# A delta-rule attention layer: other order of transposes and gates, another place for one wait, and scaled keys on ScalarE

### What does this kernel compute?

```python
mixed_qkv = silu(causal_conv(einsum('bsh,ch->bcs', x, Wqkv), conv_w))   # 4 taps
q, k = l2norm(query) / sqrt(128), l2norm(key)
def step(state, inp):
    q_t, k_t, v_t, g_t, b_t = inp
    state = state * exp(g_t)
    delta = (v_t - einsum('bhkv,bhk->bhv', state, k_t)) * b_t
    state = state + k_t * delta
    return state, einsum('bhkv,bhk->bhv', state, q_t)
core = core * rsqrt(mean(core * core) + EPS) * norm_w * silu(z)
out = einsum('bsv,hv->bsh', core.reshape(...), Wout)
x = layernorm(x + out)
x = layernorm(x + einsum('bsi,oi->bso', x, weight * scale) + bias)
```

### What was edited?

TensorE no longer waits for `blocks_out` (the inverted blocks placed in `tu`) ahead of the product `p_y`, but behind it, ahead of the quarters that read `tu`. The transposes of keys and queries (`p_qkt`) come ahead of the product `p_py`, and those of the values (`p_vt`) ahead of the second quarters (`p_sq`). ScalarE takes the tanh of keys and queries and the copy `uf` earlier, squares the transposed keys ahead of the copies `nn`, and makes the scaled keys `kd` in four activations ahead of the scaling of the output `os`; VectorE made them before in one product. VectorE has the gates, the convolution steps, the addition of the state's part, the new state and `mp` in another order.

```diff
...
 
                 if do3:
                     pe.wait_ge(d_mp, 4 * m1)
+                    pe.wait_ge(a_kd, m1)
                     pe.wait_ge(a_on, m3 + 1)
                 project(4 if do3 else 6, 1, p_q)
                 if do3:
...
                     pe.wait_ge(a_xt, m3 + 1)
                     pe.wait_ge(a_xl, m3 + 1)
                 else:
-                    wait(pe, d_kd, m1)
+                    wait(pe, a_kd, m1)
                 project(9, 2, p_v0)
                 pe.wait_ge(d_cvk, m1 + 1)
                 project(10, 3, p_v1)
...
                     pe.wait_ge(d_dl, 4 * (m3 + 1))
                     pe.wait_ge(a_xo, m3 + 1)
                     pe.wait_ge(a_vt, U * m1)
-                    pe.wait_ge(blocks_out, 16 * NBLK * (m2 + 1))
                     pe.wait_ge(zeroed, 16 * NBLK * (m2 + 1))
                     pe.wait_ge(d_og, m3 + 1)
                     units(11, p_y, lambda u: uf[:, u, 0:P], lambda u: dl[:, u])
 
                 if do2:
                     pe.wait_ge(in_x, 16)
+                    pe.wait_ge(blocks_out, 16 * NBLK * (m2 + 1))
                     if not steady:
-                        pe.wait_ge(blocks_out, 16 * NBLK * (m2 + 1))
                         pe.wait_ge(zeroed, 16 * NBLK * (m2 + 1))
                     quarters(5, 0, p_n, (lambda u, h: mp[h, r2, u, 0, h], lambda u, h: tu[h, e2, 0, u]),
                              (lambda u, h: tu[h, e2, 0, u], lambda u, h: mp[h, r2, u, 0, h]))
-
-                if do3:
-                    pe.wait_ge(a_y, m3 + 1)
-                    units(14, p_py, lambda u: mp[:, r3, u, 1, :], lambda u: ys[:, u])
 
                 pe.wait_ge(d_cv0, m1 + 1)
                 pe.wait_ge(d_kq, m1 + 1)
...
                 last.then_inc(p_qkt, 1)
 
                 if do3:
+                    pe.wait_ge(a_y, m3 + 1)
+                    units(14, p_py, lambda u: mp[:, r3, u, 1, :], lambda u: ys[:, u])
+
+                if do3:
                     unless_last(pe, loop, r, lambda: units(15, p_up, lambda u: kd[:, r3, u], lambda u: ys[:, u]))
 
                 if do3:
...
                     last = nc.tensor.matmul(bank(20, NB, 2 * P)[:, b], kq[:, r1, b, 0, :],
                                             kq[:, r1, b].rearrange("p n i -> p (n i)"), start=True, stop=True)
                 last.then_inc(p_kk, 1)
-
-                if do2:
-                    pe.wait_ge(in_x, 16)
-                    pe.wait_ge(a_n, m2 + 1)
-                    quarters(0, 5, p_sq, (lambda u, h: nn[h, 0, u], lambda u, h: tu[h, e2, 1, u]),
-                             (lambda u, h: nn[h, 1, u], lambda u, h: nn[h, 0, u]))
 
                 pe.wait_ge(d_v, m1 + 1)
                 if not steady:
...
                 for u in range(U):
                     last = nc.tensor.transpose(bank(19, U, P)[:, u], vch[:, u // NV, u % NV, :], ident)
                 last.then_inc(p_vt, 1)
+
+                if do2:
+                    pe.wait_ge(in_x, 16)
+                    pe.wait_ge(a_n, m2 + 1)
+                    quarters(0, 5, p_sq, (lambda u, h: nn[h, 0, u], lambda u, h: tu[h, e2, 1, u]),
+                             (lambda u, h: nn[h, 1, u], lambda u, h: nn[h, 0, u]))
 
             def to_channels(m):
 
...
                         last = nc.scalar.activation(wx[low, NV * n:NV * (n + 1)], by_unit(ps[6][h, 0:NV * HB]), ACT.Copy, scale=-1.0)
                     last.then_inc(a_w, 1)
                 tap0(2, cv[:, :, 0, :], 9, p_v0, d_v)
+                act.wait_ge(d_cvk, m1 + 1)
+                act.wait_ge(d_cvq, m1 + 1)
+                nc.scalar.activation(kq[:, r1], ckq[:], ACT.Tanh, scale=0.5).then_inc(a_thkq, 1)
+                if do3:
+                    act.wait_ge(p_xo, m3 + 1)
+                    for n, h in enumerate((top, low)):
+                        last = nc.scalar.activation(uf[top, NV * n:NV * (n + 1), HB:P], by_unit(ps[6][h, HB * U:HB * (U + NV)]), ACT.Copy)
+                    last.then_inc(a_xo, 1)
                 tap0(3, cv[:, :, 1, :], 10, p_v1, d_v)
                 if do3:
                     def q_scaled():
...
                                                  scale=si[:, r3, 2, u:u + 1]).then_inc(a_o1, 1)
 
                     unless_first(act, loop, r, q_scaled)
-                    act.wait_ge(p_xo, m3 + 1)
-                    for n, h in enumerate((top, low)):
-                        last = nc.scalar.activation(uf[top, NV * n:NV * (n + 1), HB:P], by_unit(ps[6][h, HB * U:HB * (U + NV)]), ACT.Copy)
-                    last.then_inc(a_xo, 1)
-                act.wait_ge(d_cvk, m1 + 1)
-                act.wait_ge(d_cvq, m1 + 1)
-                nc.scalar.activation(kq[:, r1], ckq[:], ACT.Tanh, scale=0.5).then_inc(a_thkq, 1)
                 if do3:
                     act.wait_ge(d_og, m3 + 1)
                 act.wait_ge(p_z, m1 + 1)
...
                     with act.If(loop[1] > 0):
                         act.dma_start(wh[:], wall[loop[0] + 1]).then_inc(in_w, 16)
 
+                act.wait_ge(p_qkt, m1 + 1)
+                wait(act, d_tq, m1)
+                for n in range(2 * NB):
+                    nc.scalar.activation(junk[:, n], bank(17, 4, P)[:, n], ACT.Square,
+                                         accum_out=ss[:, n:n + 1]).then_inc(a_ss, 1)
                 if do2:
                     act.wait_ge(p_n, m2 + 1)
                     nc.scalar.activation(nn[:, 0].rearrange("p u c -> p (u c)"), bank(5, 1, HB * U)[:, 0], ACT.Copy, scale=-1.0)
                     nc.scalar.activation(nn[top, 1].rearrange("p u c -> p (u c)"), part(0, low, 0, 1), ACT.Copy, scale=-1.0)
                     nc.scalar.activation(nn[low, 1].rearrange("p u c -> p (u c)"), part(0, top, 0, 1), ACT.Copy,
                                          scale=-1.0).then_inc(a_n, 1)
-                act.wait_ge(p_qkt, m1 + 1)
-                wait(act, d_tq, m1)
-                for n in range(2 * NB):
-                    nc.scalar.activation(junk[:, n], bank(17, 4, P)[:, n], ACT.Square,
-                                         accum_out=ss[:, n:n + 1]).then_inc(a_ss, 1)
                 if do3:
 
                     act.wait_ge(d_o, m3 + 1)
...
                 wait(act, d_mp, 4 * m1)
                 for u in range(U):
                     nc.scalar.activation(dec[:, u], gm[:, u], ACT.Exp, bias=si[:, r1, 0, u:u + 1]).then_inc(a_dec, 1)
+                act.wait_ge(d_wk, m1 + 1)
+                for u in range(U):
+                    last = nc.scalar.activation(kd[:, r1, u], bank(17, 4, P)[:, u // NV], ACT.Copy, scale=wk[:, u:u + 1])
+                last.then_inc(a_kd, 1)
                 if do3:
                     act.wait_ge(g_rstd, m3 + 1)
                     for u in range(U):
...
                     for h, o in ((slice(0, HB), slice(HB, P)), (slice(HB, P), slice(0, HB))):
                         last = nc.vector.tensor_tensor(vn[h, 1], tu[h, r3 % 2, 2], bank(5, U, HB)[o], ALU.add)
                     last.then_inc(d_vn, 1)
-                conv((0, 1), (0, 2), (1, 1))
                 nc.vector.tensor_tensor(si[:, r1], sc[:, m1], sc[:, m1], ALU.max).then_inc(d_si, 1)
-                conv((1, 2), (0, 3), (1, 3))
+                conv((0, 1), (0, 2), (1, 1), (1, 2))
+                if do3:
+                    nc.vector.scalar_tensor_tensor(by_batch(eq[:]), bc(tq[:, r3, NB:2 * NB], 2, NV), 4 * RMS_EPS * 4 * P,
+                                                   by_batch(si[:, r3, 6, :]), ALU.mult, ALU.mult).then_inc(d_eq, 1)
+                conv((1, 3), (0, 3))
                 if do3:
                     def against_state():
                         dve.wait_ge(a_vt, U * (m3 + 1))
...
                     unless_first(dve, loop, r, against_state)
                     if r == 0:
                         only(dve, loop[1] < 1, value_alone)
+                conv((2, 1),)
+                if do3:
                     gate(m3, (r + RING - 1) % RING)
-                conv((2, 1), (3, 1), (2, 2))
-                if do3:
-                    nc.vector.scalar_tensor_tensor(by_batch(eq[:]), bc(tq[:, r3, NB:2 * NB], 2, NV), 4 * RMS_EPS * 4 * P,
-                                                   by_batch(si[:, r3, 6, :]), ALU.mult, ALU.mult).then_inc(d_eq, 1)
-                conv((2, 3), (3, 2), (3, 3))
+                conv((2, 2),)
+                silu2(flat(kq[:, r1]), flat(ckq[:]), a_thkq, d_kq)
+                conv((3, 1), (3, 2), (2, 3), (3, 3))
                 silu2(zs[:, r1], bank(12, U, P), a_thz, d_z)
-                silu2(flat(kq[:, r1]), flat(ckq[:]), a_thkq, d_kq)
-                wait(dve, p_vt, m1)
-                silu2(flat(vch[:]), flat(cv[:]), a_thv, d_v)
                 if do3:
                     def add_state_part():
                         dve.wait_ge(p_py, m3 + 1)
...
 
                     if r == 0:
                         only(dve, loop[1] < 1, attention_alone)
-                    unless_last(dve, loop, r, new_state)
-
+                wait(dve, p_vt, m1)
```

(26 more changed lines are left out.)

### What did one profiled run look like?

One profiled execution on the slowest core, in us unless ns is written; L12 is line 12 of the kernel. 1 busy time (PEld: TensorE's weight loads), 2 busy tenths in 40 slices (PEclk: granted clock), 3 DMA queues, 4 the chain that ended last, 5 costly groups with the idle time before them and its releaser, 6 DMA issues.

```text
span 2374.5 us, 79866 instructions
## 1 busy us (share of the span) xinstructions
PE 2278.0 (96%) x23662; PEld 1854.9 (78%) x23662; DVE 2056.1 (87%) x5358; ACT 1832.1 (77%) x6426; POOL 1698.6 (72%) x4565
## 2 busy tenths in 40 slices
PE   6799999999999999999999999999999999999996
PEld 5687887878788787877878788787878878787885
DVE  5788888988889888888888888888988889888898
ACT  3678888778877787887878788788787877778872
POOL 0777777777777777777777777777777777777774
PEclk9999999999999999999999999999999999999998
DMA  3221222222222222222222222221212222122121
GB/s 144 47 57 38 46 57 43 59 43 55 43 42 59 43 55 47 40 54 47 54 48 51 46 44 51 51 52 46 57 38 50 52 46 56 42 54 44 42 60 38
DMA packets 406908, 120.91 MB, mean 51 GB/s; under 512 B 307096, under 2 KB 384744, under 8 KB 406632
## 3 DMA queue, kind: packets, MB, share of 16 engines
q1 hardware_dynamic: 402280, 103.76, 19.7%
q10 hardware_dynamic: 4608, 16.91, 2.3%
HBM read 71.35 MB, written 44.90 MB: 49 GB/s over the span
## 4 chain that ended last, share of the span: by engine, by line
PE 76%; ACT 5%; DMA 5%; SPq 5%; DVE 4%; issue 4%; POOL 1%; DVEq 0%; POOLq 0%; ACTq 0%
PE bank L366 16%; PE bank L372 16%; PE bank L466 8%; PE bank L378 8%; PE bank L538 7%; PE bank L509 4%; SPq L298 3%; ACT ys L614 3%; PE bank L391 3%; PE bank L523 2%; PE bank L494 2%; DMA from_lanes<-tl 2%; PE bank L425 2%; DMA tu<-from_lanes 2%; PE bank L530 2%
## 5 line engine op out<-in xcount | busy, mean ns | idle before, releaser
L1033 POOL TENSOR_TENSOR tl<-tl,prod 32x14 f32<-32x14 f32 (+6 forms) x1820 | 548.0, 301 | 142.6
L1029 POOL TENSOR_TENSOR prod<-lanes,tl 32x14 f32<-32x14 f32 (+6 forms) x1820 | 483.0, 265 | 132.5
L372 PE MATMUL bank<-xw,wh 128*128 (+1 forms) x2096 | 524.5, 392 | 19.5 <-issue 9.8
L372 PEld LDWEIGHTS bank<-xw,wh 128*128 128x128 f32 x2096 | 387.4, 190 | 91.4 <-issue 14.5
L807 DVE SCALAR_TENSOR_TENSOR cv<-bank,wh,cv 128x256 f32<-128x256 f32 x786 | 354.6, 480 | 72.5 <-ACT cv L609 58.6
L807 DVE SCALAR_TENSOR_TENSOR ckq<-bank,wh,ckq 128x256 f32<-128x256 f32 x786 | 344.2, 479 | 23.1 <-ACT ckq L609 8.9
L609 ACT ACTIVATE ckq<-bank,wh 128x256 f32<-128x256 f32 x262 | 124.3, 474 | 232.7 <-PE bank L372 232.7
L1016 POOL TENSOR_TENSOR tl<-lanes,cst 32x256 f32<-32x256 f32 x130 | 109.2, 840 | 267.7 <-DMA lanes<-m_rows 267.7
L466 PE MATMUL bank<-xw,wh 128*128 (+1 forms) x1048 | 260.9, 390 | 0.0
L538 PE MATMUL bank<-wo,og 128*128 128x256 f32 x1032 | 245.8, 381 | 7.9 <-DVE os L860 7.0
L378 PE MATMUL bank<-state,kq 128*128 128x256 f32 x896 | 243.3, 394 | 0.0
(11 more groups left out here) (138 smaller groups left out, 5474.5 us busy)
## 6 DMA issues: line engine op xcount, KB each, us to landing
gr<-g_rows SPq DMA_DIRECT2D x132, 256.0 KB, 3.2
m_rows<-mp SPq DMA_DIRECT2D x130, 256.0 KB
mp<-cst SPq DMA_DIRECT2D x1040, 4.0 KB, 1.8
tu<-from_lanes SPq DMA_DIRECT2D x1032, 8.0 KB, 1.7
wh<-wall ACTq DMA_DIRECT2D x16, 776.0 KB, 4.4
from_lanes<-tl SPq DMA_DIRECT2D x258, 32.0 KB
lanes<-m_rows SPq DMA_DIRECT2D x130, 32.0 KB, 1.9
wo<-wout ACTq DMA_DIRECT2D x16, 256.0 KB, 2.7
```

The source lines that it names most:

```text
L372: last = nc.tensor.matmul(bank(g, NB, WIN), w[:, n, k, :], xw[:, cx, k, :, :], start=k == 0, stop=k == KT - 1)
L1029: nc.gpsimd.tensor_tensor(part, bc(lanes[:, j, j + 1:], 2, j), bc(tl[:, 0, j, 0:j], 1, n), ALU.mult).then_inc(g_step, 1)
L1033: nc.gpsimd.tensor_tensor(tl[:, 0, j + 1:, 0:j], tl[:, 0, j + 1:, 0:j], part, ALU.subtract).then_inc(g_step, 1)
```

### What were the times without the change?

| | before |
|---|---|
| median of three runs (lowest, highest) | 2380.03 us (2378.62, 2381.19) |
| profiled execution, its own time | 2376.43 us |
| span of the profiled execution | 2374.5 us |
| TensorE busy | 2278.0 us, 96% |
| TensorE weight loads busy | 1854.9 us, 78% |
| VectorE busy | 2056.1 us, 87% |
| ScalarE busy | 1832.1 us, 77% |
| GpSimd busy | 1698.6 us, 72% |
| mean granted clock of TensorE | 0.992 |

### What happened to the run time?

Change in run time: +2.8%.

The changed kernel took 2446.16 us (median of five runs, 2443.91 to 2451.62) and the kernel before, beside it, 2380.03 us: a ratio of 1.0282, with a 95% interval of 1.0268 to 1.0296. It is 66 us slower, where 24 us less were forecast. Beside the experiments, which ran on other occasions, the kernel before took 2373.22 and 2374.61 us, so ratios are compared.

The account below looks back on a forecast made before the run. The prediction took TensorE to bound the loop, with only waits to be won: 2380 - 13 - 18 + 5 + 2 = 2356 us, range 2336 to 2382, faster by over 0.2% with a chance of 0.74.

Parts of the forecast that it names:

- TensorE bounds the loop: Whole loop: nearly every TensorE product follows the one before it, few waits are left, and only those can be won.
- the wait for VectorE's addition: Last slot of a head, ahead of the output projection: 16 waits, 7.0 us, lose the transposes' cover; 5 us added.
- the later output scaling: ScalarE: four scaled-key activations end the output's scaling some 0.8 us later, mostly covered by the next first projection; 2 us added.
- The product `p_y` no longer waiting for the placed blocks: First slot of each head: 14.0 us in 18 waits, hidden once the product runs ahead; 13 us off.
- The gap behind the first quarters: Wait of `p_py` for ScalarE's copy `ys`, filled by the transposes: 0.14 us in each of 128 slots, 18 us off.
- only the last slot pays: The lost cover ahead of the output projection was priced only in a head's last slot, 5 us.
- The strongest case against: Later scaling or VectorE's differences hold up second projection or next products: 0.25 us in 128 slots, 32 us, giving 2388 us.

### Why was the prediction wrong, and where it was right?

The forecast was 2356 us, 24 us less than before, and the kernel took 2446.16 us, 66 us more.

The main cause: VectorE finishes the key's last convolution step too late for the projection of the second value tile, which reuses the PSUM bank of the keys. TensorE waits 56.7 us in 102 times for it, 4.0 us in 3 times before, and more of it lies hidden in busy time (its weight loads wait 105.5 us for the same step, 5.6 us before). Over the 128 slots TensorE took 333.7 us from the start of the two value projections to the next product, 251.4 us before.

Moves on VectorE add up to that, against a slack of some 1.4 us: counted from the start of the slot's first projection, the step ends by the median after 5.88 us, 3.90 us before. The copy of the scalars `si` was moved into the time of GpSimd's sum `gm` and is held until that ends (median 1181 ns, 177 ns before), 1.0 us. The key's last step was put behind the query's last step and the small product `eq`, about 0.5 us. `eq` came by this into the time of another GpSimd product, and its record grew by 0.4 us (546 ns, 153 ns before). The addition of the output was put between the products `mp` and the sums `vn`, which takes 0.6 us there; as VectorE no longer makes the scaled keys ahead of `mp`, `vn` ends only 0.14 us later than before.

With the copy alone put back in the changed kernel the ratio to the kernel before is 0.9959; with the order of the steps alone put back, 0.9953; with the addition alone put back, 0.9941, and there VectorE reaches the copy ahead of the sum, so that it is not held either (189 ns). In the kernel before, the copy alone moved changes nothing (1.0002), and copy and order together cost 0.69%. So no one of them is the cause by itself; the sum is, and the held copy is its largest term.

That GpSimd holds the copy is shown by one wait: with GpSimd's sum made to start only after the copy, and nothing else touched, the copy takes 189 ns in its new place and the ratio is 0.9952. The Trainium skill says, under "SBUF — State Buffer", in the section "Who interferes with whom", that a VectorE instruction with two inputs in SBUF contends with a GpSimd instruction that reads SBUF, and that the one which issues second is blocked until the first is done. The traces agree: the copy ended 0.04 us after the sum (1275.91 and 1275.87 us), and the convolution steps, which take one input from PSUM, ran beside the sum at their usual length (four in 1.91 us).

Point by point:

- That TensorE bounds the loop, and that only waits can be won, was right for the kernel before. The step that failed is the reading that the change adds only two costs, the wait for VectorE's addition and the later output scaling. VectorE's new order of convolution steps and copy was not priced at all: the path from `vn` to the key's last step, and its 1.4 us of slack, were left out of the sum. That term measured some 77 us (2.8% above the kernel before with it, 0.4% below it with the copy put back, on 2380 us).
- The product `p_y` no longer waiting for the placed blocks: 13 us off was forecast, and that wait fell from 14.0 to 0.3 us. Right. Weight loads had waited for the blocks 62.4 us in 128 times and no longer do, so the other slots had a hidden part of this wait too, which the forecast left out.
- The gap behind the first quarters: 0.14 us in each of 128 slots. The gap closed as said, 0.76 us to 0.62 us, but the slot hardly got shorter: with GpSimd's sum made to wait for the copy, which ends the loss, TensorE took 17.50 us by the mean from one `p_y` to the next of the same head, 17.54 us before. The stretch of the next point had grown meanwhile by 0.20 us.
- The wait for VectorE's addition in the last slot of a head: 5 us more was forecast, and it went from 7.0 to 14.0 us, 2 us more than that. That only the last slot pays was wrong. From the product with the scaled keys to the output projection TensorE took 1.09 us by the mean of the other 112 slots, 0.89 us before, 22 us in all and mostly hidden in busy time; its weight loads wait for the addition 29.1 us in 80 times, 10.8 us in 16 times before.
- The later output scaling: 2 us was forecast. ScalarE now scales without idle time in front, but TensorE waits for it for 1.3 us in all, once. The strongest case against, that this scaling or VectorE's work behind it holds up the second projection or the next products in every slot, did not come about: from the first projection to the products with `vn` it is 1.87 us by the mean of those 112 slots, 1.86 us before; the slowdown came by another way.
- Not foreseen were waits put down to "issue", for nothing that the profile shows: from 9.8 to 16.8 us at the projections, and 5.6 and 4.4 us at the output projection and the products with the state. With the key's step in time the kernel gained 0.4 to 0.6%, 10 to 14 us, where 24 us were forecast: the 22 us at the output projection and these waits stand against the gains. No run separates them, and what makes the "issue" waits was not tried.

### What carries over to other kernels?

Before an operation of VectorE with two SBUF operands is moved, look at what GpSimd does at the new place: a 28-element copy cost 1.0 us there, and waiting for GpSimd shows as a longer record, not as idle time. Price every move on an engine that is off the critical path by the slack of the path it lies on, here from `vn` to the release of a PSUM bank; several moves that each fit into the slack may not fit together. If an order cannot be changed, a wait on the engine that has idle time can be the cure.

### What did the runs show of the hardware?

A sum of 128x512 elements on GpSimd (1.27 us) held a VectorE copy of 128x28 elements that began 0.11 us later to its own end, 1.20 us instead of 0.18 us. A VectorE product of 128x4 elements that began during a GpSimd product on 32 partitions took 0.53 us instead of 0.15 us, and in 95 of 128 slots such a long record ended 0.02 to 0.03 us after GpSimd's, so the trace shows the same hold where GpSimd uses 32 partitions; no run moved that product to test it. GpSimd's sum itself kept its length, 1.27 us by the median in the kernels before and after.
